# Reordering the blocks of a cross-attention loop and the hand-over to the next two layers, in a six-layer decoder on eight cores

### Which function is being tuned?

```python
# cross attention: 32 query heads of 8, 8 key heads, windows of 64 (own) and 32 (context)
q = heads(concat([ssm_states, hidden_states], -1) @ Wq, 32)
k, v = heads(hidden_states @ Wk, 8), heads(hidden_states @ Wv, 8)
...
scores = einsum('bhqd,bhkd->bhqk', q, kcat) / sqrt(8) + bias
scores = where(mask, scores, -inf)
o = einsum('bhqk,bhkd->bhqd', softmax(scores, -1), vcat)
x = layernorm(x + o.reshape(B, T, 256) @ Wo)
# 8-bit layer
x_fp8 = clip(x / s, -448, 448).astype(float8_e4m3fn)
x = layernorm(x + einsum('bsi,oi->bso', x_fp8.astype(f32) * s, w))
# causal attention
pattern = softmax(where(causal, -1e9, q @ k.T / sqrt(128)), -1)
x = layernorm(x + einsum('bhse,hde->bsd', pattern @ v, W_O))
```

### Which lines change?

All query blocks are transposed ahead of the loop: `queries_transposed(2)` and `(3)` go from half 0 behind the last first-pass unit of half 0, into banks 4 and 5, and ScalarE copies them there; GpSimd takes over the two gathers of keys that ScalarE did; `keys_out(1, 1)` moves ahead of the maxima of half 1. Sample 0's residual and its statistics (`cross_added`) go between the last two maxima. The last half has its own order: two dummy matmuls after the next to last maxima, then the weighted values of half 2, two steps of the second pass, the 8-bit layer's transposes and product with dummy matmuls around them, the outputs of half 2, and then the other four steps. The weighted values of half 3 go ahead of the first causal projection; the first value projection is split in two around the first scores; and sample 1's remaining steps come one unit later each. `scores_t` is moved out of `cross_tensor` with `pe` as an argument and a wait for `c_qte >= 3 + k` for n == 0 and k < 2; its body is otherwise the same and not shown.

```diff
@@ -589,7 +589,7 @@
...
         c_wo = sem("c_wo")
-        X_BANK, PJ_BANK, K_BANKS, Q_BANK = (3, 4), (5, 6), ((3, 4), (7, 6)), (5, 4, 6, 7)
+        X_BANK, PJ_BANK, K_BANKS, Q_BANK = (3, 4), (5, 6), ((3, 4), (7, 6)), (5, 4, 4, 5)
         OX_BANK = (6, 1)
...
@@ -747,9 +744,7 @@
...
                 if n >= 2:
-                    pe.wait_ge(c_kte, 4)
-                if n == 3:
-                    pe.wait_ge(c_mte, 4)
+                    pe.wait_ge(c_qte, (2, 1)[n - 2])
                 pairs_transposed(Q_BANK[n], n // 2, n % 2, c_qt)
...
@@ -795,17 +790,19 @@
...
             pe.wait_ge(c_qf, B)
-            for unit in range(UNITS):
-                scores(0, unit)
-                if unit == 1:
-                    keep_busy(6, 1)
-                elif unit == 2:
-                    queries_transposed(1)
-                    keys_transposed(1, 0)
-                elif unit == 3:
-                    keys_transposed(1, 1)
-                    keep_busy(5, 1)
-            for n in range(HALVES):
+            scores(0, 0)
+            scores(0, 1)
+            keep_busy(6, 1)
+            scores(0, 2)
+            queries_transposed(1)
+            keys_transposed(1, 0)
+            scores(0, 3)
+            keys_transposed(1, 1)
+            queries_transposed(2)
+            queries_transposed(3)
+            pe.wait_ge(c_kte, 3)
+            keep_busy(7, 4)
+            for n in range(HALVES - 1):
                 maxima_transposed(n)
...
@@ -813,31 +810,35 @@
...
                     outputs_transposed(pe, 1)
-                scores_t(n, 0)
-                scores_t(n, 1)
+                scores_t(pe, n, 0)
+                scores_t(pe, n, 1)
                 if n == 2:
...
                 scores(n + 1, 3)
-                if n % 2:
-                    weighted_values(pe, n - 1)
-                scores_t(n, 2)
-                scores_t(n, 3)
-                if n == 0:
-                    queries_transposed(2)
-                elif n == 1:
+                if n == 1:
+                    weighted_values(pe, 0)
+                scores_t(pe, n, 2)
+                scores_t(pe, n, 3)
+                if n == 1:
                     outputs_transposed(pe, 0)
-                elif n == HALVES - 1:
-                    fp8_transposed(pe, 0)
-                scores_t(n, 4)
-                if n == 0:
-                    queries_transposed(3)
-                elif n == HALVES - 1:
-                    fp8_product(pe, 0)
-                    outputs_transposed(pe, n - 1)
-                scores_t(n, 5)
+                scores_t(pe, n, 4)
+                scores_t(pe, n, 5)
+            pe.wait_ge(c_mx, 15)
+            keep_busy(1, 2)
+            maxima_transposed(HALVES - 1)
+            weighted_values(pe, HALVES - 2)
+            scores_t(pe, HALVES - 1, 0)
+            scores_t(pe, HALVES - 1, 1)
+            keep_busy(1, 1)
+            fp8_transposed(pe, 0)
+            keep_busy(1, 2)
+            fp8_product(pe, 0)
+            outputs_transposed(pe, HALVES - 2)
+            for k in range(2, STEPS_T):
+                scores_t(pe, HALVES - 1, k)
...
@@ -874,10 +875,8 @@
...
             queries_out(1)
-            act.wait_ge(s_later, 16 * CROSS_LOADS)
-            act.wait_ge(c_kte, 2)
-            for part in range(2):
-                keys_gathered(nc.scalar.copy, 0, part)
+            queries_out(2)
+            queries_out(3)
             for n in range(HALVES):
...
@@ -887,14 +886,12 @@
...
                     nc.scalar.activation(pT[s][kind][:, m].rearrange("p g j t -> p (g j t)"), bank[weight_bank(n, k)][:, 0:8 * width], ACT.Exp)                        .then_inc(c_ex, 1)
+                    if n == HALVES - 1 and k == 1:
+                        fp8_scalar(act, 0)
                     if k == 1:
                         maxima_out(n, slice(0, TALL))
-                    if n == 0 and k >= 4:
-                        queries_out(k - 2)
                     if n == 2 and k == 0:
                         output_out(act, 0)
-                    if n == HALVES - 1 and k == 2:
-                        fp8_scalar(act, 0)
...
@@ -950,7 +947,7 @@
...
             pool.wait_ge(c_kte, 2)
-            for part in range(2, 4):
+            for part in range(4):
                 keys_gathered(nc.gpsimd.tensor_copy, 0, part)
...
@@ -1003,6 +1000,7 @@
...
             own_terms(0)
+            keys_out(1, 1)
             for n in range(HALVES - 1):
...
@@ -1010,23 +1008,20 @@
...
                 maxima(n + 1, 1)
-                if n == 0:
-                    keys_out(1, 1)
                 maxima(n + 1, 2)
+                if n == 2:
+                    cross_added(dve, 0)
                 maxima(n + 1, 3)
...
                     over_sums(dve, 0)
-            cross_added(dve, 0)
             ln_apply(dve, "cross", 0)
...
             ln_apply(dve, "fp8", 0)
-            values_out(dve, HALVES - 1)
-            over_sums(dve, HALVES - 1)
...
@@ -1143,17 +1138,18 @@
...
-        def causal_values(pe, u):
+        def causal_values(pe, u, parts=range(KD)):
             if not is_unit(u) or u % 2:
...
                 pe.wait_ge(a_ze, u - 1)
-            if u == 0:
-                pe.wait_ge(s_big, 16 * BIG_LOADS)
-            for k in range(KD):
+            else:
+                pe.wait_ge(c_ex, STEPS_T * HALVES)
+            for k in parts:
                 last = nc.tensor.matmul(bank[VZ_BANK][:, :], a_xT[:, i, k, :], wv_a[:, k, 2 * m * AE:(2 * m + 4) * AE], start=k == 0, stop=k == 1)
-            last.then_inc(a_vs, 1)
+            if k == KD - 1:
+                last.then_inc(a_vs, 1)
...
@@ -1663,17 +1659,18 @@
...
             causal_input(pe, 0)
+            weighted_values(pe, HALVES - 1)
             causal_projected(pe, 0)
-            weighted_values(pe, HALVES - 1)
-            causal_values(pe, 0)
-            outputs_transposed(pe, HALVES - 1)
+            causal_values(pe, 0, (0,))
             for u in range(UNITS_A + 2):
...
                     causal_values(pe, u)
-                if u == 1:
+                else:
+                    causal_values(pe, 0, (1,))
+                if u == 2:
                     output_projected(pe, 1)
-                elif u == 3:
+                elif u == 4:
                     fp8_product(pe, 1)
...
@@ -1681,16 +1678,19 @@
...
                 if u == 0:
+                    outputs_transposed(pe, HALVES - 1)
+                elif u == 1:
                     output_transposed(pe, 1)
...
                 causal_summed(pe, u - 2)
-                if u == 2:
+                if u == 3:
                     fp8_transposed(pe, 1)
                 elif u == 4:
+                    ternary_totals(pe, 0)
+                elif u == 5:
                     causal_input(pe, 1)
-                    ternary_totals(pe, 0)
                 elif u == 11:
...
@@ -1724,7 +1724,7 @@
...
                 queries_keys_out(act, u + 1)
-                if u == 0:
+                if u == 1:
                     output_out(act, 1)
...
@@ -1735,11 +1735,12 @@
...
                 head_outputs_out(act, u - 1)
-                if u == 2:
+                if u == 1:
+                    prepare_decay(act)
+                elif u == 3:
                     fp8_scalar(act, 1)
-                elif u == 4:
+                elif u == 5:
                     causal_input_out(act, 1)
-                elif u == 5:
                     ternary_logarithms(act)
...
@@ -1759,14 +1760,16 @@
...
         def middle_vector(dve):
+            values_out(dve, HALVES - 1)
             for u in range(UNITS_A + 1):
                 causal_maxima(dve, u)
-                if u == 2:
+                if u == 1:
+                    over_sums(dve, HALVES - 1)
+                elif u == 3:
                     ln_apply(dve, "cross", 1)
                     fp8_round(dve, 1)
-                elif u == 4:
+                elif u == 5:
                     ln_apply(dve, "fp8", 1)
-                elif u == 5:
                     ternary_bounds(dve, 0)
...
```

More of the change, by code:

```diff
@@ L663, in weighted_values, with scores_t @@
             last.then_inc(c_pv, 1)
+        def scores_t(pe, n, k):
+            i, s = divmod(n, 2)
+            kind, m = PARTS[k]
+            b = weight_bank(n, k)
+            pe.wait_ge(c_mte, 4 * n + m + (3 if kind == 1 else 1))
+            if STEPS_T * n + k >= 2:
+                pe.wait_ge(c_ex, STEPS_T * n + k - 1)
+            if n == 0 and k < 2:
+                pe.wait_ge(c_qte, 3 + k)
+            if s == 0 and m == 0:
+                pe.wait_ge(c_kg, 4 * i + 4)
+            width = SLIM if kind == 2 else TALL
+            for g in range(4):
+                cols = slice(2 * width * g, 2 * width * (g + 1))
+                for part in range(2 if kind == 2 else 1):
+                    if kind == 0:
+                        keys, out, at = slice(LATE, LATE + T), slice(0, 128), slice(T - TALL, T)
+                    elif kind == 1:
```

(13 more changed lines are left out.)

### Where does the old version spend its time?

The page is one execution under the profiler, slowest core; times in us unless marked ns, Lnnn a source line. Parts: engine busy times, 40 slices in busy tenths (PEclk is TensorE's granted clock), DMA queues, the critical chain, the costliest instruction groups (busy, mean ns, idle before and its releaser), DMA issues.

```text
span 198.9 us, 3934 instructions; the slowest of 8 cores (197.1 to 198.9 us)
## 1 busy us (share of the span) xinstructions
PE 168.9 (85%) x1445; PEld 124.6 (63%) x1450; DVE 127.5 (64%) x372; ACT 103.5 (52%) x255; POOL 49.0 (25%) x110
## 2 busy tenths in 40 slices
PE   0996998787598965898899999999979998877880
PEld 0873776644445643768687979797958877543440
DVE  1079986697464677023665478868797337698873
ACT  2467842576855586025577767544334665160610
POOL 8330044696500011000101000001005055334721
PEclk9999999999969999599999999999999999999999
DMA  6899999970000004994112000000000000000000
GB/s 166 258 292 195 211 390 308 316 282 35 3 3 3 0 3 133 265 330 171 53 54 51 5 0 2 3 0 0 0 5 0 0 0 3 0 0 0 0 29 27
DMA packets 5666, 17.89 MB, mean 90 GB/s; under 512 B 784, under 2 KB 2960, under 8 KB 4880
## 3 DMA queue, kind: packets, MB, share of 16 engines
q1 hardware_dynamic: 5648, 17.64, 30.2%
HBM read 17.38 MB, written 0.26 MB: 89 GB/s over the span
## 4 chain that ended last, share of the span: by engine, by line
PE 54%; DVE 29%; ACT 6%; issue 5%; DMA 2%; POOL 2%; POOLq 0%; DVEq 0%; ACTq 0%
PE pair L1142 14%; PE pair L1155 8%; PE pair L1202 5%; DVE work L974 3%; PE pair L1187 3%; PE pair L1165 3%; DVE xw L486 3%; PE pair L317 2%; DMA first<-in_first 2%; PE pair L684 2%; PE pair L1176 2%; PE pair L662 2%; PE pair L693 2%; PE pair L1467 1%; DVE work L1342 1%
## 5 line engine op out<-in xcount | busy, mean ns | idle before, releaser
L1142 PEld LDWEIGHTS pair<-work,big 128*128 128x128 f32 x256 | 32.0, 201 | 3.8 <-issue 2.9
L1142 PE MATMUL pair<-work,big 128*128 128x128 f32 x256 | 33.0, 285 | 0.5 <-ACT work L1208 0.5
L231 POOL TENSOR_SCALAR rstd<-mv 128x1 f32<-128x1 f32 x12 | 3.2, 265 | 93.0 <-DVE mv L227 92.8
L974 DVE TENSOR_REDUCE work<-pair 128x4 f32<-128x640 f32 x16 | 12.8, 820 | 7.8 <-PE pair L693 7.7
L1233 ACT ACTIVATE work<-work 128x128 f32<-128x128 f32 x32 | 12.6, 394 | 9.3 <-DVE work L1251 9.1
L1269 DVE COPY work<-pair 128x256 f32<-128x256 f32 x16 | 6.8, 424 | 16.2 <-PE pair L1176 16.1
L1202 PE MATMUL pair<-big,work 128*128 128x256 f32 x64 | 16.6, 382 | 0.5 <-ACT work L1240 0.5
L1155 PE MATMUL pair<-big,work 128*128 128x512 f32 x32 | 15.8, 615 | 0.1
L889 ACT ACTIVATE xw<-pair 128x512 f32<-128x512 f32 (+1 forms) x24 | 11.7, 526 | 7.3 <-PE pair L717 7.0
L1216 ACT ACTIVATE work<-pair 128x256 f32<-128x256 f32 x16 | 6.1, 380 | 13.2 <-PE pair L1142 13.2
L1240 ACT COPY work<-pair 128x256 f32<-128x256 f32 x16 | 6.0, 372 | 12.4 <-PE pair L1187 12.3
(11 more groups left out here) (284 smaller groups left out, 368.9 us busy)
## 6 DMA issues: line engine op xcount, KB each, us to landing
big<-in_WQ SPq DMA_DIRECT2D x1, 2048.0 KB, 18.4
big<-in_WK SPq DMA_DIRECT2D x1, 2048.0 KB, 23.5
big<-in_WV SPq DMA_DIRECT2D x1, 2048.0 KB, 23.3
xw<-in_w SPq DMA_DIRECT2D x2, 1024.0 KB, 8.7
big<-in_WO SPq DMA_DIRECT2D x1, 2048.0 KB, 14.2
xw<-in_w SPq DMA_DIRECT2D x4, 256.0 KB, 3.5
big<-in_kM SPq DMA_DIRECT2D x1, 704.0 KB, 13.2
w_in<-in_W_x SPq DMA_DIRECT2D x1, 512.0 KB, 5.5
```

The costliest lines, as they stand in the source:

```text
L974: nc.vector.tensor_reduce(mx[:, i, 4 * s + unit, :].rearrange("p (j m) -> p m j", m=2), pair[score_pair(unit)][:, :, 0:2 * WINDOW].rearran ...
L1142: last = nc.tensor.matmul(bank[QK_BANK][:, (2 * w + hl) * T:(2 * w + hl + 1) * T], wqk_a[:, w, k, h * AE:(h + 1) * AE], a_xT[:, i, k, :], ...
```

### What were the times without the change?

| | |
|---|---|
| time, median of 3 runs | 201.01 us (200.65 to 201.06) |
| profiled execution, its own time | 200.68 us |
| its span on the slowest core | 198.9 us (other cores 197.1 to 198.7) |
| TensorE matmul busy | 168.9 us, 85% of the span |
| VectorE, ScalarE, GpSimd busy | 127.5, 103.5, 49.0 us |
| TensorE busy from 73 to 76, 76 to 79 and 79 to 81 us | 2.57 of 3, 1.60 of 3 and 0.75 of 2 us |
| granted clock from 54 to 56, 56 to 58 and 79 to 85 us | 0.68, 0.50 and 0.50 |
| granted clock from 50 to 54, 62 to 76 and 87 to 119 us | 1.00 |

### What happened to the run time?

Change in run time: -1.1%.

| | before | after |
|---|---|---|
| time, median of 4 runs | 200.85 us (200.65 to 201.06) | 198.57 us (198.01 to 199.25) |
| profiled execution, its own time | 200.68 us | 199.25 us |
| its span, slowest core and fastest core | 198.9 and 197.1 us | 197.5 and 193.7 us |

The ratio is 0.9888, with a 95% interval of 0.9849 to 0.9926. The forecast was 194.8 us and 192.7 at the least to 198.3 at the most, so the time lies above the range, and the gain is 2.3 us where 6.2 was forecast.

What follows compares the result with a forecast made beforehand. From about 81 us TensorE was taken to bound the causal units, so an earlier first projection moves the end. Terms 1.9 + 1.2 + 1.4 + 1.8 + 0.3 + 0.4 = 7.0 us, less 0.8, gave 194.8 us (192.7 to 198.3).

Steps and rivals of the forecast that it cites:

- the first part of the change: All changes up to the last half: 1.9 us at the boundary of half 1 plus 1.2 us from the clock.
- the allowance: 0.8 us taken off the 7.0 us sum for engines colliding at the new places and a clock falling elsewhere.
- the cost of moving the query blocks: Ahead of the loop: two transposes and 2.06 us of ScalarE, claimed to fit while TensorE waits for half 0's own terms.
- its sentence on the other side: Clock still falls at both places, added gathers delay half 0's second pass, sample 1's later steps stall causal units: 201.5 us.
- the clock would not fall there: Behind the boundary of half 1, at 0.50 from 56 to 58 us before: without the gap no fall, 1.2 us.
- its first term: Boundary of half 1: no wait for ScalarE's last query copy, and VectorE freed by the earlier key copy, 1.9 us.
- The residual ahead of the last maxima: Last half: sum, statistics and power run beside the maximum and own terms, 1.4 us off the chain to 8-bit rounding.
- The first causal projection: Time before it filled by dummy matmuls and late second-pass steps: 1.8 us, plus 0.3 for weighted values, 0.4 for the wait.

### Why was the prediction wrong?

**The direction was right, the size was not.** The kernel went from 200.85 to 198.57 us, a gain of 2.3 us; 6.2 were forecast, from a sum of 7.0 less 0.8 for collisions of engines and a clock that may fall elsewhere. Those two were the right kinds of loss, but the first part of the change, put at 3.1 us in the sum, gave nothing in the metric: the allowance was far too small.

**The main cause: GpSimd took over two gathers of keys, and they ran beside the own terms that everything in the loop waits for.** The forecast said that the cost of moving the query blocks fits into time in which TensorE waits for the own terms of half 0. (The own terms are the negative maxima that VectorE writes into the query blocks, five operations of 128x16 that depend on each other.) It counted TensorE and ScalarE, and took the own terms' own length for fixed: this is the step that failed. GpSimd's gathers grew from 1.16 to 2.92 us and lay over the first four of the five operations, and the five grew from 1.65 us to 3.07. With the gathers held back until they were done, they took 0.95 us. With only the two gathers put back on ScalarE, the kernel took 196.47 us instead of 198.57: 2.1 of the 3.8 us missing. Of these, 1.1 us can be read on the cores with a full clock, where the stretch from the own terms of half 0 to those of half 2 went from 13.8 to 12.7 us; for the rest the runs show only that in the traced execution the falls of the clock were shorter there too (3.4 us each against 6.8 us on the two slowest cores). The forecast had named the gathers only in its sentence on the other side, as a delay of the second pass.

The own terms read two tensors in SBUF, which is where the Trainium skill's page "SBUF — State Buffer", section "Who interferes with whom", says that VectorE contends with a GpSimd instruction that reads SBUF. The traces agree: one such operation took 0.87 us beside a gather and 0.18 without. The maxima, which have one input and read it from PSUM, took 0.8 us either way. Read one by one on core 4, GpSimd's four copies end at 45.55, 46.31, 46.87 and 47.43 us, and the first four own terms end right behind them, at 45.58, 46.40, 46.91 and 47.51. How many operations of a chain are caught so depends on how the two rows meet: beside the four gathers of sample 1 the own terms of half 1 took 1.61 us on the same core, where two of the five took 0.22 us each, next to the start of a copy.

**The clock did not stay up.** The forecast said that without the wait at the boundary of half 1 the clock would not fall there, worth 1.2 us. The price was near: before, four of eight cores had the full clock there already, and a fall cost 1.3 us on the others (14.4 against 15.7 us from the own terms of half 0 to those of half 2). What failed is that the wait was taken for the reason: with it gone, TensorE was still busy for only 2.80 of 4 us between 50 and 54 us on core 4, and the clock fell to 0.50 (1.2 GHz) after 52 us on cores 1, 2 and 4. On 4 and 2 the same stretch took 16.2 and 16.4 us against 13.8, and these two set the time. Six dummy matmuls ahead of that boundary, between about 50 and 54 us, left no such fall in the trace and gave 197.51 us. Seven more dummy matmuls in the gap of 46 to 48 us did not: 198.14 us, with three cores at 0.50. The Trainium skill's page "TensorE: Matmul & The Clock Gate", Part 1, describes a gate that follows TensorE's recent activity and whose effect varies between runs of the same kernel. The traces agree so far: core 0 of the changed kernel had a mean granted clock of 0.997, 0.996, 0.986 and 0.986 in four executions, and within one execution the clock fell on some cores and not on others, though cores 0, 5 and 7 had been as little busy as core 4 (2.78 of 4 us).

**Together these two are the loop's loss.** With the gathers held back and the six dummy matmuls, the kernel took 196.37 us, 2.2 us less than the change as it was made, with all cores within 1.2 us and no fall of the clock in the loop. With the first part of the change undone as a whole (the query blocks, the gathers and the copy of keys back in their old places) it took 198.48 us, like the whole change: the 3.1 us forecast for that part came to nothing in the metric. The mechanism of its first term, the wait of 1.82 us for ScalarE's last copy of queries, was right: the wait fell to 0.34 us, and with the two gathers back on ScalarE the stretch shrank from 14.4 to 12.7 us on cores with the full clock, 1.7 us where 1.9 were forecast.

**The residual ahead of the last maxima: near.** It was to run beside the maxima instead of behind them, for 1.4 us. On core 4, from the last own terms to the first causal transposes it took 9.47 us before and 7.85 after, 1.6 less; the residual in its new place delayed these own terms by about 0.5 us (10.74 to 11.23 us from the third half's to the last's). The net is 1.1. The normalizing itself came 2.05 us sooner behind the last own terms (2.87 us after their start before, 0.82 after); 0.4 of that went again at the 8-bit layer, where ScalarE, busy with exponentials, copied the transposed values only at 76.57 us, 0.45 us after TensorE had them.

**The first causal projection: the mechanism was right, the sum too large.** Filling the time before it was to keep the clock up, for 2.5 us with the weighted values and the wait ahead of it. The clock was at 1.00 from 76 to 88 us on all eight cores. The projection took 2.05 us instead of 3.79, and the weighted values 1.51 instead of 1.87. From the first causal transposes to the end the eight cores took 119.0 us on average before and 117.2 after, a gain of 1.8 where 2.5 were forecast. The rest went, as far as the rows show, into the causal units, where sample 1's steps now come a unit later: TensorE waits 1.15 us for sample 1's rounding at 103.96 us, as against 0.29 us for the 8-bit layer before; that is 0.9 us more, about what is missing, and on all eight cores the wait is 1.14 or 1.15 us. The timeline of the kernel after:

```profile
101.78 1.03 PE L1198 MATMUL pair<-big,work 128*128 128x256 f32 x4
103.96 0.29 PE L1061 MATMUL pair<-identb,work 128*128 128x128 bf16 x2 [1.15 <-DVE work L1056]
```

**What stays open.** With the gathers held back and the six dummy matmuls, 196.4 us is still 1.6 us above the forecast. The shortfalls of the residual and of the projection account for about 1 us of it (0.3 and 0.7), and the gathers that then stand on the path are in it too (TensorE waits 1.16 us for them); two gathers on ScalarE together with the dummy matmuls were not tried. Nor do the runs show which core falls and why, or why a fall lasted 6.8 us on two cores of the changed kernel and 3.4 us on each of the four that fell with the gathers on ScalarE.

### What carries over to other kernels?

When work moves to an idle engine, look at what the neighbours run at that moment: a GpSimd copy laid over a chain of short VectorE operations nearly doubled the chain (1.65 to 3.07 us), on the path of all engines. Read a stage on all eight cores before pricing a fall of the clock, since the metric is the slowest core: 0.6 us gained on four cores was worth nothing while two cores lost 2.5 us to a fall of the clock. And a wait taken away does not by itself keep the clock up: here the stretch around it had to be filled as well.

### What did the runs show of the hardware that was not expected?

- A VectorE operation on 128x16 elements with both inputs in SBUF took 0.17 to 0.23 us alone and up to 0.90 us beside GpSimd copies of 0.6 to 1.0 us each, and ended 0.03 to 0.09 us behind the end of such a copy. Beside GpSimd's short copies of 128x64 (0.23 us each) it took 0.19 to 0.23 us.
- In one execution of one program the granted clock fell on three of eight cores after 52 us, and for different lengths: for 3.4 us on core 1, and for 6.8 us, until 60.4 and 60.6 us, on cores 2 and 4.
- The cores reach the loop up to 1.4 us apart (own terms of half 0 start at 43.66 to 45.08 us after, 43.42 to 45.00 before), and on the cores that kept the full clock this skew stays to the end (spans of 193.7 to 195.1 us after).
